# Moving the prelude of a four-layer transformer kernel into the program of its first attention

### Which function is being tuned?

```python
x = x + _L0_xattn_ref(_layernorm(x), ctx, ctx, Wc, bc)     # x (16,128,256), ctx (16,128,64), f32
x = x + _L0_ffn_ref(_layernorm(x), ...)
...                                                        # layers 1 to 3, each an attention and an ffn

def _L0_xattn_ref(q, k, v, Wc, bc):                        # 4 key groups of 4 heads, 16 columns a head
    qh = q.reshape(b, s, 4, 4, 16).transpose(0, 2, 3, 1, 4)
    kh = k.reshape(b, s, 4, 16).transpose(0, 2, 1, 3)
    vh = v.reshape(b, s, 4, 16).transpose(0, 2, 1, 3)
    probs = softmax(einsum('bghsd,bgtd->bghst', qh, kh) / 4)
    out = einsum('bghst,bgtd->bghsd', probs, vh)
    return out.transpose(0, 3, 1, 2, 4).reshape(b, s, 256) @ Wc.T + bc

# in layers 1 and 2 the context's keys are turned before use, by the same values in both:
kv_rope = kv_c * cos[None] + _rotate_half(kv_c) * sin[None]
```

### What does the change do?

The prelude block is gone and its work stands in the first attention's block. X comes in four parts of four tiles, the first part as the first transfer; C follows, then the first quarter of `kd` (the attention's keys), then `wc`, `bc` and CTX, and the rest of X and `kd` in turn. The six key steps stand in VectorE's list one each in tiles 8 to 13, ahead of a block's reciprocal. The key transposes stand behind the transposes of the last block of four heads and ahead of its values. The KVT copies come last on ScalarE. On POOL the first two inverse roots go ahead of the filling of `va`. `kr` and `t1` lie in another part of the arena.

```diff
-        with nc.Block() as block:          # the prelude, with all its engines' programs
-            ...
                 @block.sync
                 def _(sp):
+                    sp.dma_start(X[:, 0:KQ, :], ins["x"][:, 0:KQ, :]).then_inc(S["x0"], 16)
+                    sp.dma_start(C[:, :], ins["consts"]).then_inc(G["consts"], 16)
                     for q in range(4):
                         sp.dma_start(kd[:, KQ * q:KQ * q + KQ, :], ...).then_inc(S[f"kd{q}"], 16)
                         if q == 0:
                             sp.dma_start(wc, ins["w0c"]).then_inc(S["w"], 16)
                             sp.dma_start(bc, ins["b0c"]).then_inc(S["w"], 16)
+                            sp.dma_start(CTX[:, :, :], ins["ctx"]).then_inc(G["ctx"], 16)
+                        if q < 3:
+                            sp.dma_start(X[:, KQ * (q + 1):KQ * (q + 2), :], ...).then_inc(S[f"x{q + 1}"], 16)
                     load_f0(sp)
...
                 def _(pool):
+                    pool.memset(mhalf[:, :], -0.5).then_inc(G["half"], 1)
+                    pool.memset(warm[:, :], 0.0).then_inc(G["half"], 1)
+                    pool.wait_ge(G["half"], 2)
+                    root_pool(pool, S, 0)
+                    root_pool(pool, S, 1)
+                    pool.memset(va, 0.0).then_inc(S["pl"], 1)
                     pool.wait_ge(G["ctx"], 16)
-                    pool.memset(va, 0.0).then_inc(S["pl"], 1)
                     pool.wait_ge(S["pl"], 1)
                     for g in range(4):
                         pool.tensor_copy(v4[:, :, g, 16:32], CTX[:, :, 16 * g:16 * g + 16]).then_inc(S["pl"], 1)
...
-                    root_pool(pool, S, 0)
-                    root_pool(pool, S, 1)
                     pool.wait_ge(S["w"], 32)
                     biased(0)
                     biased(1)
...
                 def _(dve):
+                    def turned_keys(n):        # one of the prelude's six key steps, each with its wait
+                        ...
-                    dve.wait_ge(G["x"], 16)
+                    dve.wait_ge(S["x0"], 16)
...
                         if b == 2 and k + 2 < TILES:
+                            if (k + 2) % KQ == 0:
+                                dve.wait_ge(S[f"x{(k + 2) // KQ}"], 16)
                             stats_dve(dve, S, k + 2, 16.0)
+                        if b == 1 and 8 <= k:
+                            turned_keys(k - 8)
...
                 def _(act):
...
+                    for q in range(4):
+                        act.wait_ge(G["kvt"], q + 1)
+                        act.activation(KVT[:, 4 * q:4 * q + 4, :], ps[:, q, :]..., ACT.Copy).then_inc(G["kvs"], 1)
+                    act.wait_ge(G["kvs"], 4)
...
                 def _(pe):
+                    pe.wait_ge(G["consts"], 16)
                     rows_pe(pe, S, 0, S["xnT"])
                     scores(0, 0)
                     pe.wait_ge(S["pl"], 5)
...
+                        if s == BLOCKS + 1:
+                            pe.wait_ge(G["kv"], 6)
+                            pe.wait_ge(S["exp"], BLOCKS)
+                            for q in range(4):
+                                for n in range(4):
+                                    t = pe.transpose(ps[:, q, n * P:(n + 1) * P], kr[:, 4 * q + n, :], ident)
+                                t.then_inc(G["kvt"], 1)
```

More of the change, by code:

```diff
@@ L466, in build @@
         NORM = "bn seen mv var rstd xn xT xnT sc dve"
-        with nc.Block() as block:
[L470 to L517, removed]
         BLOCKS = 4 * TILES
@@ L653, in layer0_attn @@
         def layer0_attn():
-            S = sems("a0", PIPE + " w kd0 kd1 kd2 kd3 pl xb")
+            S = sems("a0", PIPE + " w kd0 kd1 kd2 kd3 x0 x1 x2 x3 pl xb")
             A = Arena()
@@ L662, in layer0_attn @@
             KQ = TILES // 4
+            kr = A.take(TILES * 2 * DC).rearrange("p (t n) -> p t n", t=TILES)
+            t1 = A.take(TILES * DC).rearrange("p (t n) -> p t n", t=TILES)
             with nc.Block() as block:
@@ L671, in _ @@
                             sp.dma_start(bc, ins["b0c"]).then_inc(S["w"], 16)
+                            sp.dma_start(CTX[:, :, :], ins["ctx"]).then_inc(G["ctx"], 16)
+                        if q < 3:
+                            sp.dma_start(X[:, KQ * (q + 1):KQ * (q + 2), :], ins["x"][:, KQ * (q + 1):KQ * (q + 2), :]).then_inc(S[f"x{q + 1}"], 16)
                     load_f0(sp)
@@ L707, in added, with tab @@
                         added_dve(dve, S, k)
-                    dve.wait_ge(G["x"], 16)
+                    st = Steps(dve, G["kv"])
+                    hc = DC // 2
+                    def tab(name, a, b):
+                        return const(name)[:, a:b].rearrange("p (a n) -> p a n", a=1).to_broadcast([P, TILES, b - a])
+                    def turned_keys(n):
+                        if n == 0:
+                            dve.wait_ge(G["consts"], 16)
+                            dve.wait_ge(G["ctx"], 16)
+                            st(dve.tensor_tensor(t1[:, :, 0:hc], CTX[:, :, hc:DC], tab("sink", 0, hc), ALU.mult))
+                        if n == 1:
+                            st(dve.tensor_tensor(t1[:, :, hc:DC], CTX[:, :, 0:hc], tab("sink", hc, DC), ALU.mult))
+                        if n == 2:
+                            st(dve.tensor_tensor(kr[:, :, 0:DC], CTX[:, :, :], tab("cosk", 0, DC), ALU.mult))
+                        if n == 3:
+                            st(dve.tensor_tensor(kr[:, :, 0:DC], kr[:, :, 0:DC], t1, ALU.add))
+                        if n == 4:
+                            st(dve.tensor_copy(kr[:, :, DC:2 * DC], kr[:, :, 0:DC]))
+                        if n == 5:
+                            st(dve.tensor_copy(KVA[:, :, :], kr[:, :, 0:DC]))
+                    dve.wait_ge(S["x0"], 16)
                     stats_dve(dve, S, 0, 16.0)
@@ L740, in _ @@
                             halves_act(act, S, k - 1)
+                    for q in range(4):
+                        act.wait_ge(G["kvt"], q + 1)
+                        act.activation(KVT[:, 4 * q:4 * q + 4, :], ps[:, q, :].rearrange("p (k t) -> p k t", k=4), ACT.Copy).then_inc(G["kvs"], 1)
+                    act.wait_ge(G["kvs"], 4)
                 @block.tensor
```

### What did one profiled run look like?

One profiled execution on the slowest core, in us unless ns is written; L12 is line 12 of the kernel. 1 busy time (PEld: TensorE's weight loads), 2 busy tenths in 40 slices (PEclk: granted clock), 3 DMA queues, 4 the chain that ended last, 5 costly groups with the idle time before them and its releaser, 6 DMA issues. The chain is left out here.

```text
span 2023.1 us, 32812 instructions
## 1 busy us (share of the span) xinstructions
PE 1767.1 (87%) x11917; PEld 1187.5 (59%) x11917; DVE 1206.0 (60%) x2483; ACT 838.7 (41%) x3225; POOL 828.6 (41%) x808
## 2 busy tenths in 40 slices
PE   5997999997899997666999999988999799994895
PEld 3663333333877774344888888865555466664672
DVE  5776999996166656995444444435642255556334
ACT  4773455453256654442444434442111156651340
POOL 4662466663164443554555555530000033330446
PEclk8998999998699997767999999996999889995897
DMA  5002000002010004000000000001000100004354
GB/s 235 2 1 74 0 1 0 0 0 74 17 30 1 1 1 157 1 1 1 2 2 2 2 2 2 2 15 51 1 0 0 25 1 1 1 1 181 109 132 130
DMA packets 20498, 63.68 MB, mean 31 GB/s; under 512 B 4180, under 2 KB 12636, under 8 KB 18004
## 3 DMA queue, kind: packets, MB, share of 16 engines
q1 hardware_dynamic: 15972, 49.66, 6.9%
q0 software_dynamic: 4368, 11.93, 2.4%
HBM read 51.21 MB, written 10.35 MB: 30 GB/s over the span
## 5 line engine op out<-in xcount | busy, mean ns | idle before, releaser
L573 ACT ACTIVATE prb<-ps,nmx 128x128 f32<-128x128 f32 x1024 | 361.3, 382 | 127.2 <-DVE nmx L532 126.9
L567 POOL TENSOR_TENSOR prb<-prb,rden 128x512 f32<-128x512 f32 x256 | 264.9, 1040 | 361.3 <-DVE rden L537 361.2
L573 ACT ACTIVATION_READ_ACCUMULATOR prb<-ps,nmx 128x1 f32 x1024 | 227.8, 222 | 0.0
L1384 POOL TENSOR_TENSOR arena<-arena 128x256 f32<-128x256 f32 x192 | 135.2, 729 | 183.9 <-DVE arena L1408 183.9
L541 DVE COPY prT<-ps 128x512 f32<-128x512 f32 x192 | 130.4, 679 | 113.2 <-PE ps L587 111.8
L532 DVE TENSOR_REDUCE nmx<-ps 128x4 f32<-128x512 f32 x256 | 169.7, 679 | 6.9 <-PE ps L1179 5.6
L587 PE MATMUL ps<-C,prb 128*128 128x128 f32 x768 | 123.5, 284 | 24.0 <-POOL prb L567 12.9
L889 PE MATMUL ps<-arena 128*128 128x512 f32 x256 | 129.0, 627 | 9.1 <-ACT arena L950 9.1
L897 PE MATMUL ps<-arena 128*128 128x512 f32 x256 | 129.0, 628 | 0.0
L2236 PE MATMUL ps<-arena 128*128 128x512 f32 x256 | 121.3, 619 | 4.7 <-DVE arena L2373 4.3
L1190 PE MATMUL ps<-arena,cT 128*128 128x256 f32 x512 | 124.0, 386 | 0.0
(11 more groups left out here) (363 smaller groups left out, 3629.9 us busy)
## 6 DMA issues: line engine op xcount, KB each, us to landing
y_rows<-prb SPq DMA_DIRECT2D x47, 128.0 KB, 1.7
arena<-in_ctx_pairs SPq DMA_DIRECT2D x4, 1024.0 KB, 7.9
arena<-in_w3gu SPq DMA_DIRECT2D x1, 4096.0 KB, 13.3
X<-in_x SPq DMA_DIRECT2D x1, 2048.0 KB, 8.6
arena<-in_w0r SPq DMA_DIRECT2D x1, 2048.0 KB
arena<-in_w0e SPq DMA_DIRECT2D x1, 2048.0 KB
arena<-in_w1o SPq DMA_DIRECT2D x1, 2048.0 KB, 9.6
arena<-in_w1q SPq DMA_DIRECT2D x1, 2048.0 KB, 7.9
```

The source lines that it names most:

```text
L567: pool.tensor_tensor(PR[k % 2][:, heads(b), :], PR[k % 2][:, heads(b), :], cols(rden[:, heads(b)], P), ALU.mult).then_inc(S["nrm"], 1)
L573: t = act.activation(PR[k % 2][:, h, :], ps[:, b, (h % 4) * P:(h % 4 + 1) * P], ACT.Exp, bias=nmx[:, h:h + 1], accum_out=sums[:, h:h + 1])
L1384: pool.tensor_tensor(qr[:, u, f, :, :], qc[:, u, f, :, :], qs[:, u, 1 - f, :, :], ALU.add).then_inc(S["qs"], 1)
```

### How fast was the old version?

| | |
|---|---|
| time, median of 3 runs | 2024.77 us (2020.79 to 2026.5) |
| profiled execution | 2024.94 us, its span 2023.1 us |
| prelude, start to the last KVT copy | 0 to 15.03 us |
| first attention, first to last instruction | 15.45 to 166.62 us |
| next block's first VectorE step | 167.14 us |
| from issue to landing: C (423 KB), CTX (512 KB), X (2,048 KB) | 3.4, 4.2, 8.6 us |
| the six key steps on VectorE | 0.69, 0.69, 1.23, 1.23, 0.69, 0.69 us |
| the 16 key transposes on TensorE, the 4 KVT copies on ScalarE | 3.49 us in all, about 0.6 us each |
| busy in 80 to 120 us | PE 37.80, DVE 31.27, ACT 31.04, POOL 24.58 us of 40 |

### Did it help?

The kernel now needs 0.54% less time.

| | before | after |
|---|---|---|
| time, median of 15 runs each | 2026.5 us (2017.77 to 2033.64) | 2016.01 us (2009.52 to 2029.74) |
| ratio, 95% interval | | 0.9946 [0.9928, 0.9963] |
| profiled execution, its span | 2024.94 us, 2023.1 us | 2011.21 us, 2009.4 us |
| first scores, first transposes of shares | 21.92, 27.66 us | 8.89, 15.14 us |
| last output of the first attention | 166.20 us | 161.01 us |

The kernel is faster by 0.54%, about 10.9 us by the ratio (the medians differ by 10.5); the interval is 7.5 to 14.6 us.

What follows compares the result with a forecast made beforehand. The prediction took loads and the prelude's chain to bound the head, and TensorE in a tight ring with VectorE and POOL the middle. Sum: 2024.8 - 12 - 1.5 + 4 + 3.1 = 2018.4 us, range 2011.5 to 2023.5.

Steps and rivals of the forecast that it cites:

- Head: At the kernel's start: reordered loads bring the first transposes of shares near 15 us instead of 27.66; 12 us off.
- Clock: First tiles: with sparse work TensorE's clock fall to 0.50 may be partly missed; 1.5 us off of about 3.5.
- Middle: Tiles 8 to 13: six key steps delay the next transposes, 0.5 us four times and 1.0 twice; 4 us on.
- Tail: End of first attention: 16 key transposes take 2.5 us, ScalarE's copies outlast last output by about 0.9; 3.1 us on.

### Why the prediction came out near, with three of its four terms off

Forecast were 2018.4 us and a gain of 6.4 us, from a sum of four terms. Measured were 2016.01 us and a gain of 10.9 us (7.5 to 14.6), so the forecast gain lies below the interval. That the terms add up to so near a time is in part luck: their errors cancel.

**The main cause of the gain** is that the first attention starts while the loads still run, instead of behind a block that first turned all keys. With X in one transfer in the old order and all else as changed, the next block started at 167.99 us instead of 162.37 and the ratio was 0.9983 [0.9963, 1.0004]: the gain inside the attention was gone. With the keys turned at the head again, but inside the one block and with X in parts, the next block started at 162.22; in the kernel before it is 167.14. So it is the merge with the early first part of X that pays, and turning the keys later is worth -0.1 to 1.4 us beyond it. A kernel that splits X and keeps the prelude block was not run; in the trace before, X had landed at 10.2 us and the attention's first step came at 15.49, behind the key chain and the boundary, so nothing there waited for X.

**Head, 12 us off.** Held. The first transposes of shares came at 15.14 us (forecast 15) instead of 27.66, and the second half of the scores at 12.65 (forecast near 12) instead of about 23. The context landed at 11.0 us (forecast near 10). The lead was 12.5 us there, and 11.4 us one block later, as the third reduction had to wait 1.25 us for that second half of the scores.

**Clock, 1.5 us off.** Wrong in sign. The prediction took the column of granted clock at its word, 1.00 ahead of the first tiles, and allowed for a fall that would be partly missed. But the prelude's 16 transposes took 3.49 us in the trace before, and 1.96 us at the full rate after, so they ran mostly at 1.2 GHz: there was no full rate at the start to keep. In the changed kernel TensorE ran at the low rate until about 28 us, which is more of the first tiles than before, and the lead shrank by 1.7 us, from 11.4 to 9.7. In an execution with the same head but the keys in a later block the full rate came at about 23 us, and 11.66 us of lead were left. So this term ranges over 2 us between executions of one head. The Trainium skill (TensorE: Matmul & The Clock Gate, "Part 1: The HAM clock gate") has the array at 1.2 GHz by default and the number of slow matmuls at a start differing between runs of one kernel; the first agrees with these traces, where the changed kernel's first two transposes took 0.66 us against 0.38 at the full rate. The second is seen here only between two kernels with one head (28 and 23 us): the changed kernel's own two traces both reached the full rate at about 28 us.

**Middle, 4 us on.** Too large. The prediction gave each key step its length less 0.3 us, on which its own figures make 3.4 us and not 4 (four times 0.39, twice 0.93). With the clock undisturbed the six steps cost 1.3 us together, in a second trace of the changed kernel and in one with added matmuls at its head alike; the second trace shows how. Here is a long step there (1.22 us, L684) and its twin place in the kernel before:

```profile
111.86 0.68 DVE L481 TENSOR_REDUCE nmx<-ps 128x4 f32<-128x512 f32 x1
112.46 1.22 DVE L684 TENSOR_TENSOR arena<-arena 128x1024 f32<-128x1024 f32 x1
113.71 0.18 DVE L486 RECIPROCAL rden<-sums 128x4 f32<-128x4 f32 x1
113.81 0.66 DVE L490 COPY prT<-ps 128x512 f32<-128x512 f32 x1
```

```profile
120.87 0.68 DVE L532 TENSOR_REDUCE nmx<-ps 128x4 f32<-128x512 f32 x1
121.46 0.17 DVE L537 RECIPROCAL rden<-sums 128x4 f32<-128x4 f32 x1
122.35 0.69 DVE L541 COPY prT<-ps 128x512 f32<-128x512 f32 x1 [0.72 <-PE ps L587]
```

Before, VectorE waited 0.72 us for TensorE ahead of the copy. A short step of 0.69 us fits into that wait and cost about 0.05 us; a step of 1.22 cost about 0.6. A short step put its reciprocal 0.72 us later, but the copy behind it not at all, so POOL's shares, which wait for the reciprocal, had slack; the prediction had followed POOL and given it 0.3 us. In the first trace of the changed kernel the loss was 2.8 us, because the granted clock fell to 0.50 from 117.0 to 120.4 us. Of four traces with key steps in the tiles two show such a fall, of three without none; that the steps cause it is possible but not shown.

**Tail, 3.1 us on.** Right in kind, too large: 2.1 us in both traces (6.9 to 4.8, and 8.4 to 6.3), 1.7 of it up to the last output and 0.4 behind it. (The two parts that the prediction named, 2.5 and 0.9, make 3.4.) The 16 transposes took 1.96 us and not 2.5, four times the 0.63 of a group of four, and ScalarE's copies took 2.06 us for all four, ending 0.25 us behind the last addition and not 0.9.

**The sum.** By the traces it is 12.5 - 1.1 - 1.7 - 1.3 (or 2.8) - 2.1, so 6.3 (or 4.8) us at the next block and 6.2 (or 5.6) us at 200 us. The forecast of 6.4 is close to that by luck: a clock term 3.2 us too kind stood against middle and tail terms 2.2 to 3.7 us too hard.

**What stays open** is the difference between about 6 us of lead in the traces and 10.9 us measured, 0.9946 in each of two sets of runs. The first pair of traces ends with a lead of 13.8 us, but 7 of these arise between 1600 and 1640 us, where the granted clock was 0.50 for most of 34 us in one and for about 17 us in the other; a second trace of the same changed kernel had the long stretch and ended with 3.1 us. That makes one trace's gain there a matter of the execution. Leads move elsewhere too: with matmuls of zeros added at the head 8.8 us at 200 us became 5.8 at 503, with the clock at 0.50 for 10.2 us near 476 where the kernel before has 3.4, and with the keys in a block of their own 1.5 us at 200 us became -4.9 at 1590. None of this explains a median. All five kernels with the merged block measured faster than their lead at 200 us: the two sets of the changed kernel by 10.9 us against 5.6 and 6.2, the keys at the head by 6.7 against 5.6, X whole in the old order by 3.4 against 0.0, the keys in a block of their own by 3.4 against 1.5, the head with added matmuls by 14.2 against 8.8. The order is nearly that of the leads, with 1 to 5 us on top. The fastest run of each kernel, 2017.77 of 56 before and 2009.36 of 23 changed, are 8.4 us apart, also more than the leads. Either the one trace of the kernel before was better than its median up to 200 us or behind, or the merged program gets the short stretches more often: of its six traces three have the short stretch near 1600 us, and the kernel before has one trace, with the long one. No run here tells these apart.

### What carries over to other kernels?

Merging a prelude into the first stage pays by what the stage can start on early, so put the first tile's data and what the first matmul needs ahead in the queue, and look for the filler (here POOL's `va`) that becomes the next wait. To price work put into another engine's pipeline, find that engine's own wait next to the insertion point: what fits into it was nearly free here, and only the rest was paid, whatever the busy share said. And judge a change of a few us by the lead of twin instructions right behind the place that was changed, in two traces of the same kernel, before reading anything into the end of the span.

### What did the runs show of the hardware that was not expected?

VectorE and POOL held each other up at two places where both worked in SBUF. In the changed kernel's head, in both of its traces, a normalisation that takes 0.41 us elsewhere took 2.72 us, beside POOL's filling of `va`. Not every instruction does: in the kernel before, a BATCH_NORM_STATS2 at 15.49 took its usual 0.43 us beside the same filling.

```profile
8.39 2.65 POOL L638 MEMSET arena<- 128x3072 f32 x1
8.46 2.72 DVE L503 TENSOR_SCALAR xn<-X,MV,RS 128x256 f32<-128x256 f32 x1 [0.69 <-POOL RS L511]
```

With the keys at the head it was POOL that waited: its four copies took 3.33 us beside VectorE's key steps, against 1.42 us in the kernel before.

```profile
6.02 3.33 POOL L640 COPY arena<-CTX 128x256 f32<-128x256 f32 x4 [2.46 <-DMA CTX<-in_ctx]
6.07 0.90 DVE L678 TENSOR_TENSOR arena<-CTX,C 128x512 f32<-128x512 f32 x1 [6.07 <-DMA CTX<-in_ctx]
```

The Trainium skill (SBUF — State Buffer, "SBUF: two separate sides") describes a port pair that VectorE and GpSimd share as an exclusive lock: among the instructions that need it, whoever starts first holds it for the whole instruction. The first pair of lines agrees in that VectorE's, begun second, ended only behind POOL's, 11.18 against 11.04. It hardly lay on the path: the reduction at 11.11 us also needed the scores that ended at 10.97. The second did: with the keys at the head VectorE's six steps took 5.81 us from the first start to the last end, against 5.39 before, and the first scores waited for the end of that chain.
